# Expert weights in twelve loads, earlier bias rows, and moved filler matmuls in a three-stage fused kernel

**Profile.** One profiled execution on the slowest core, in us unless ns is written; L12 is line 12 of the kernel. 1 busy time (PEld: TensorE's weight loads), 2 busy tenths in 40 slices (PEclk: granted clock), 3 DMA queues, 4 the chain that ended last, 5 costly groups with the idle time before them and its releaser, 6 DMA issues. The chain is left out here.

```text
span 435.5 us, 10528 instructions
## 1 busy us (share of the span) xinstructions
PE 408.1 (94%) x2828; PEld 328.1 (75%) x2828; DVE 327.4 (75%) x1297; ACT 243.3 (56%) x987; POOL 217.3 (50%) x264
## 2 busy tenths in 40 slices
PE   7799999999999759989999999999899999999995
PEld 2477776767775359989999996467778888887873
DVE  6655767776765648777777761679999999999973
ACT  2323333333332335655566553787789998877775
POOL 3111454444535746666555553448787775452120
PEclk9857999999999999999999999999999999999999
DMA  7999911010100343352222213300000000000000
GB/s 245 300 411 411 363 50 33 24 33 19 38 20 30 93 106 98 87 166 65 74 74 66 70 57 98 121 2 2 2 1 8 8 8 13 8 9 12 9 14 24
DMA packets 25486, 35.64 MB, mean 82 GB/s; under 512 B 4382, under 2 KB 18308, under 8 KB 25172
## 3 DMA queue, kind: packets, MB, share of 16 engines
q1 hardware_dynamic: 20820, 26.04, 18.5%
q0 software_dynamic: 3504, 7.48, 5.4%
q10 hardware_dynamic: 1104, 1.45, 1.0%
HBM read 25.53 MB, written 9.42 MB: 80 GB/s over the span
## 5 line engine op out<-in xcount | busy, mean ns | idle before, releaser
L542 ACT ACTIVATE rT<-bank,wbuf 128x128 f32<-128x128 f32 x220 | 62.6, 368 | 49.2 <-PE bank L694 49.2
L694 PE MATMUL bank<-lower,onesb 128*128 128x512 bf16 x255 | 85.5, 407 | 2.7 <-POOL lower L370 2.1
L831 PEld LDWEIGHTS bank<-ident,wx 128*128 128x128 f32 x608 | 69.1, 141 | 23.5 <-issue 9.1
L426 POOL DMA_INDIRECT said<-tiles_a,rows_y x55 | 61.1, 1111 | 42.9 <-DVE rows_y L1160 36.4
L831 PE MATMUL bank<-ident,wx 128*128 128x128 f32 x608 | 78.8, 274 | 3.7 <-ACT wx L610 2.1
L493 ACT ACTIVATE sT<-bank 128x16 f32<-128x16 f32 x128 | 23.4, 183 | 85.5 <-PE bank L694 85.5
L694 PE MATMUL bank<-tiles_a,wbuf 128*128 128x128 f32 x440 | 58.5, 276 | 3.2 <-DVE tiles_a L1158 2.9
L694 PEld LDWEIGHTS bank<-gs,wpk 128*128 128x128 f32 x256 | 43.0, 211 | 21.7 <-DVE gs L1037 17.8
L694 PE MATMUL bank<-wbuf,rT 128*128 128x128 f32 x440 | 58.3, 275 | 0.6 <-ACT rT L542 0.6
L694 PEld LDWEIGHTS bank<-tiles_a,wbuf 128*128 128x128 f32 x440 | 53.4, 192 | 3.9 <-DVE tiles_a L1158 3.2
L694 PE MATMUL bank<-gs,wpk 128*128 128x16 f32 x256 | 50.5, 273 | 5.2 <-DVE gs L1037 4.0
(11 more groups left out here) (228 smaller groups left out, 823.1 us busy)
## 6 DMA issues: line engine op xcount, KB each, us to landing
wx<-in_wx SPq DMA_DIRECT2D x1, 12336.0 KB, 38.2
xin<-lists SPq DMA_DIRECT2D x55, 64.5 KB
wx<-in_b SPq DMA_DIRECT2D x1, 1536.0 KB, 42.8
ctxT<-in_ctxT SPq DMA_DIRECT2D x1, 1024.0 KB, 7.6
res_dram<-x SPq DMA_DIRECT2D x16, 64.0 KB, 1.5
x<-res_dram POOLq DMA_DIRECT2D x1, 1024.0 KB, 8.2
out<-x SPq DMA_DIRECT2D x16, 64.0 KB, 1.5
said<-tiles_a,rows_y POOLq DMA_INDIRECT x55
```

The source lines that it names most:

```text
L426: pool.indirect_dma_start(said[:, :], bass.IndirectOffsetOnAxis(ap=rows_y[:, o % 8:o % 8 + 1], axis=0), yS[:, o % 4, :], None).then_inc(st ...
L542: ins = s.activation(hT[:, j % 2, tcol(c)], bank[2 + j % 2][:, tcol(c)], ACT.Gelu, bias=wbuf[:, j % 3, W_B1 + c:W_B1 + c + 1])
L694: return nc.tensor.matmul(o, l, r, start=start, stop=stop, skip_group_check=True)
L831: return nc.tensor.matmul(o, i, ident[:], start=start, stop=True, is_transpose=True, skip_group_check=True)
```

**Starting point.**

- median of 3 runs: 438.09 us
- the profiled execution's own time: 437.18 us
- its span: 435.5 us
- TensorE busy: 408.1 us (94%)
- VectorE / ScalarE / GpSimd busy: 327.4 / 243.3 / 217.3 us
- steps of the scan: about 11.5 to 139 us
- first transpose of an expert tile: 153.5 us
- `x` back from DRAM in the expert loop: issued at 186.9 us
- granted TensorE clock 18 to 38 us: 0.50 of full speed
- granted clock 52 to 56 us, 96 to 100 us: 0.57, 0.59
- DMA share 20 to 52 us: 1.02 to 1.04

**Task.**

```python
x = x + scan_attention(layernorm(x), ctx)     # 128 steps, each needs the state of the step before
#   r = decay*r + ctx_t*ctx_t ; inp = (q_t*r) @ Wi.T + bi ; g = sigmoid(inp @ Wg.T + bg)
#   state = tanh((g*state + (1-g)*inp) @ A.T + inp @ Bm.T) ; out = state @ Wo.T + bo
x = x + moe(layernorm(x))                     # 24 experts, the best 2 of each token, gelu, D=128, F=512
x = x + cross_attention(layernorm(x), ctx, lengths)
x = x + (attention over 16 heads of each token, then 8 experts weighted by a softmax)
# x and ctx: 16 x 128 x 128, float32; the 2048 tokens are 16 tiles of 128
```

**Change tried.**

`wx` is loaded by twelve transfers of two experts each, and one for the second bias, each issued behind the store of a residual tile, where there was one transfer of 12.3 MB and one of 1.5 MB at the start; `LD_MOE` counts 18 transfers. The last bias rows (`bqkv`) are loaded ahead of GpSimd's ten fills instead of behind them. VectorE copies the weights of expert tiles 0 and 1 before it copies their inputs, after a wait for all scatters. The preparations for the last stage move to later tiles. In the scan, step k=1 of tiles 2 to 13 gets a filler (there was none), steps k=0 and k=1 of tiles 14 and 15 have one in place of two, and six fillers behind the scan move from step 2 to step 3.

```diff
--- before.py
+++ after.py
@@ -33,6 +33,7 @@
 LW = D + 1
 ZW = 4
 AHEAD, BEHIND = 2, 3
+LD_MOE = 5 + NE // 2 + 1
 
 
 W_NAMES = ("WiT", "WgT", "AT", "BmT", "Wo0T", "Win", "Wo1T", "Wo2T", "Wq", "Wo")
@@ -287,7 +288,7 @@
                 some = slice(Y_AT[g], Y_AT[g + 1])
                 eng.dma_start(yg[k][:, some, :], y[:, some, :]).then_inc(ld_y[g], 16)
 
-        DRAIN_FILL = {2: 6, 12: 6, 18: 4}
+        DRAIN_FILL = {3: 6, 12: 6, 18: 4}
         FIRST, STOP = -AHEAD * STEPS + 4, (TILES + BEHIND) * STEPS
 
 
@@ -310,12 +311,14 @@
             sp.dma_start(lens_i[:], a["lens"].to_broadcast([P, B])).then_inc(ld_moe, 16)
             sp.dma_start(bcb[:], a["bcb"].to_broadcast([P, D + NX])).then_inc(ld_moe, 16)
 
-            sp.dma_start(wx[:, :, 0:W_B2], a["wx"]).then_inc(ld_moe, 16)
-            sp.dma_start(wx[:, :, W_B2:WX], a["b2"].to_broadcast([P, NE, D])).then_inc(ld_moe, 16)
 
             for i in range(TILES):
                 sp.wait_ge(res_ok, i + 1)
                 sp.dma_start(res_dram[i * P:(i + 1) * P, :], x[:, i, :]).then_inc(st_res, 16)
+                if 2 * i < NE:
+                    sp.dma_start(wx[:, 2 * i:2 * i + 2, 0:W_B2], a["wx"][:, 2 * i:2 * i + 2, :]).then_inc(ld_moe, 16)
+                if 2 * i == NE:
+                    sp.dma_start(wx[:, :, W_B2:WX], a["b2"].to_broadcast([P, NE, D])).then_inc(ld_moe, 16)
 
             sp.wait_ge(k_made, 6)
             sp.wait_ge(endrow_ok, 1)
@@ -413,10 +416,10 @@
                     g.tensor_tensor(x[:, i, :], x[:, i, :], xn[:, i, :], ALU.add).then_inc(res_ok, 1)
             pool.wait_ge(k_made, 6)
             pool.wait_ge(endrow_ok, 1)
+            pool.wait_ge(p_o, TILES)
+            pool.dma_start(bqkv[:, 0:3 * D], a["bqkv"]).then_inc(ld_bqf, 16)
             for e in range(FILL_AT[2], FILL_AT[4]):
                 zero_fill(pool, e, st_zero[2] if e < FILL_AT[3] else st_rows)
-            pool.wait_ge(p_o, TILES)
-            pool.dma_start(bqkv[:, 0:3 * D], a["bqkv"]).then_inc(ld_bqf, 16)
 
             for j in range(NT + 4):
                 if j >= 4:
@@ -425,21 +428,21 @@
                     pool.wait_ge(rows_ok, o + 1)
                     pool.indirect_dma_start(said[:, :], bass.IndirectOffsetOnAxis(ap=rows_y[:, o % 8:o % 8 + 1], axis=0),
                                             yS[:, o % 4, :], None).then_inc(st_y[o % 4], 16)
-                if j == 12:
+                if j == 16:
                     pool.wait_ge(bq3, 1)
                     pool.dma_start(bq_dram.rearrange("k c -> (k c)").unsqueeze(0), bqkv3[:].rearrange("p k c -> p (k c)")).then_inc(st_dram, 16)
-                if j == 14:
+                if j == 18:
                     pool.wait_ge(st_dram, 16)
                     pool.wait_ge(rowsd_0, 1)
                     pool.dma_start(rowsd[0:3, 0:3 * D], bq_dram).then_inc(ld_bq, 16)
                     pool.dma_start(rowsd[0:3, 3 * D:4 * D], rows_dram[:, R_BO:R_BO + D]).then_inc(ld_bq, 16)
-                if j == 16:
+                if j == 20:
                     pool.wait_ge(st_res, 16 * TILES)
                     pool.dma_start(x[:], res_dram.rearrange("(t b) d -> t b d", b=B)).then_inc(ld_back, 16)
-                if j == 20:
+                if j == 26:
                     pool.wait_ge(routeT_ok, 1)
                     pool.dma_start(route_dram.rearrange("q (i p) -> (q i) p", p=P), routeT[:]).then_inc(st_dram, 16)
-                if j == 24:
+                if j == 30:
                     pool.wait_ge(st_dram, 32)
                     pool.dma_start(routeD[:], route_dram.rearrange("q (t b) -> t q b", b=B)).then_inc(ld_back, 16)
 
@@ -522,7 +525,7 @@
             act.wait_ge(endrow_ok, 1)
             for e in range(FILL_AT[1], FILL_AT[2]):
                 zero_fill(act, e, st_zero[1])
-            act.wait_ge(ld_moe, 112)
+            act.wait_ge(ld_moe, 16 * LD_MOE)
             act.wait_ge(ld_w, 16)
             act.wait_ge(p_wkv, 2)
             act.wait_ge(k_dve, 2)
@@ -710,10 +713,7 @@
 
                     pe.wait_ge(gs_ok, n + 1)
                     mm(bank[j % 2][:, k * B:(k + 1) * B], W("AT"), gs[:, n % 2, :], start=False, stop=False).then_inc(u_ok, 1)
-                    if j >= TILES - 2:
-                        keep_warm(2)
-                    elif k != 1 or j < 2:
-                        keep_warm()
+                    keep_warm(2 if j >= TILES - 2 and k > 1 else 1)
                 keep_warm(DRAIN_FILL.get(n - T, 0))
                 if k == 1 and (m := tile(j + 1)) is not None:
                     pe.wait_ge(retd, m + 1)
@@ -771,7 +771,7 @@
             pe.wait_ge(s_v, TILES)
             pe.wait_ge(ln1_t, TILES)
             pe.wait_ge(rank_ok, TILES)
-            pe.wait_ge(ld_moe, 112)
+            pe.wait_ge(ld_moe, 16 * LD_MOE)
             mm(bank[6][0:1, 2 * D:4 * D], bd, wkv[:, D:3 * D]).then_inc(p_wkv, 1)
             mm(bank[2][:, 0:2 * D], wkv[:, 0:D], wkv[:, D:3 * D]).then_inc(p_wkv, 1)
 
@@ -814,7 +814,7 @@
                 if k + 1 < NT:
                     hidden(k + 1)
                 yout(k)
-                if k == 6:
+                if k == 14:
 
                     pe.wait_ge(route_ok, 1)
                     pe.wait_ge(bq3, 1)
@@ -1173,10 +1173,11 @@
 
             bsum = bqkv[:, 3 * D:6 * D]
             dve.wait_ge(tab_ok, 1)
-            dve.wait_ge(ld_moe, 112)
+            dve.wait_ge(ld_moe, 16 * LD_MOE)
             copy_w(0)
+            dve.wait_ge(scattered, 16 * 2 * TILES)
+            copy_w(1)
             copy_in(0)
-            copy_w(1)
             copy_in(1)
             for j in range(2, NT + 2):
                 if j >= 3:
@@ -1185,7 +1186,7 @@
                     copy_in(j)
                     copy_w(j)
 
-                if j == 2:
+                if j == 8:
                     v.memset(rowsd, 0.0).then_inc(rowsd_0, 1)
                     v.tensor_scalar(bcb[:, D:D + NX], bcb[:, D:D + NX], -1.0, None, ALU.mult)
                     lens_ok = mark(v.tensor_copy(lens[:], lens_i[:]))
@@ -1194,23 +1195,23 @@
                     v.tensor_copy(bsum[:, 0:D], bqkv[:, 0:D])
                     dve.wait_ge(p_wkv, 2)
                     summed = mark(v.tensor_tensor(bsum[:, D:3 * D], bank[6][0:1, 2 * D:4 * D], bqkv[:, D:3 * D], ALU.add))
-                if j == 3:
+                if j == 9:
                     dve.wait_ge(dchain, summed)
                     chain(v.tensor_copy(bqkv3[:, 0, :], bsum))
                     summed = mark(v.tensor_tensor(bsum, bsum, bqkv3[:, 0, :], ALU.subtract))
-                if j == 4:
+                if j == 10:
                     dve.wait_ge(dchain, summed)
                     chain(v.tensor_copy(bqkv3[:, 1, :], bsum))
                     chain(v.tensor_tensor(bsum, bsum, bqkv3[:, 1, :], ALU.subtract))
                     v.tensor_copy(bqkv3[:, 2, :], bsum).then_inc(bq3, 1)
-                if j == 5:
+                if j == 13:
                     dve.wait_ge(mix_e, 1)
                     chain(v.tensor_scalar(mixs[:], mixe[:], 1.0, None, ALU.add))
                     routed = mark(v.reciprocal(route[:, 0, :], mixs[:]))
-                if j == 6:
+                if j == 14:
                     dve.wait_ge(dchain, routed)
                     v.tensor_tensor(route[:, 1, :], mixe[:], route[:, 0, :], ALU.mult).then_inc(route_ok, 1)
-                if j == 10:
+                if j == 18:
                     dve.wait_ge(p_route, 1)
                     v.tensor_copy(routeT[:], bank[7][0:2 * TILES, 0:P]).then_inc(routeT_ok, 1)
                 if (t := seq(j - 12)) is not None:
```

**Outcome.** Change in run time: -1.3%.

The changed kernel takes 432.51 us (median of 4 runs, 431.33 to 434.69) against 438.43 us before. The ratio is 0.9874, 95% interval 0.983 to 0.9918: 5.5 us faster by the ratio, 5.9 us by the medians. The profiled executions do not show all of it: 434.69 us after (the slowest of four) against 437.18 us before.

A forecast was written before the change was run, and what follows sets the result against it. Scan of 128 dependent steps, 55 expert tiles, then attention run in sequence; SyncE's queue becomes the expert stage's limit. Terms -1.1 - 0.9 + 0.3 - 0.7 = -2.4 us give 435.7 us, range 431.8 to 438.4.

The forecast's parts named there:

- a queue that becomes the next limit: Expert stage: SyncE issues one fill or load every 1.1 to 1.2 us, leaving about 1.1 us of 2.94 gained.
- The term of the fillers: Scan: twelve added fillers prevent one of two short half-clock stretches, near 52 and 96 us, 0.84 us each: -0.9 us.
- the long early stretch at half clock: Scan, 18 to 38 us: costs about 4 us, mostly stays, shortened a little without the weight traffic: -0.7 us.
- longer steps: Scan: the added fillers lengthen their steps, +0.3 us against the gain in clock.
- its way to the other side: Scan: fillers lengthen twelve steps by 0.21 us (+2.5), no half-clock stretch goes: 439.5 us; slower by over 0.3%: chance 0.10.
- the whole wait of 2.94 us for the bias rows: Expert stage, third tile: TensorE idles 2.94 us while VectorE waits 3.80 for bias rows behind ten fills; loading first removes it.
- the earlier copy of the second tile's weights: Expert stage start: gives nothing, since TensorE already runs its first two tiles back to back.
- The weights in twelve pieces: Scan: the pieces end long before the experts start and cost nothing; less early weight traffic shortens the long stretch, -0.7 us.
- an idle TensorE at 16.6 to 17.8 us: Before the long early half-clock stretch: idle from a late small transfer issued ahead of the weights; the stretch follows it.

**Why the direction was right and the gain larger than forecast.**

The change made the kernel 1.26% faster (interval 0.82% to 1.7%; 438.43 to 432.51 us). The forecast was 435.7 us, with a range that went down to 431.8. The direction held, and so did the two mechanisms that carry most of it, fillers that keep the clock and a queue that becomes the next limit. The term of the fillers was sized too small. The forecast's account of the long early stretch at half clock was not shown.

**Main cause: the fillers at step k=1 keep TensorE at full clock.** With these twelve fillers alone in the kernel before, the time fell by 0.69% (3.0 us, interval 0.31% to 1.08%). With all the filler edits taken out of the changed kernel, it was only 0.49% faster than before instead of 1.26%. The traces show how: between 40 and 140 us, three profiles with no filler at step k=1 have 2, 2 and 3 stretches at half clock (1.2 of 2.4 GHz) and the five with it have none. Tiles of the scan outside such stretches keep their length (7.35 against 7.34 us), so the fillers act through the clock. In the kernel before, a stretch lasts about 3.5 us and costs 0.86 us: three steps take 1.05 to 1.33 us in it instead of 0.88, and the steps behind it give a little back. Behind the scan the fillers at step k=1 keep nothing: a stretch at 148 to 151 us is in five of the eight profiles, that of the changed kernel among them, and TensorE waited for its next input behind it there anyway (0.73 us). The Trainium skill (TensorE: Matmul & The Clock Gate, Part 1: The HAM clock gate) says that the clock of the array is set by how busy TensorE has been recently. By that rule these fillers raise the clock; the traces agree, with 0 against 2 or 3 stretches.

**The step that was mis-sized.** The forecast priced a stretch at 0.84 us, four steps of 0.21 us more each. The size was right (0.86) by partly offsetting errors: three steps that lose 0.17 to 0.45 us each. But it let the fillers remove only one of two, and so wrote 0.9 us for the term that measured about 3.0. Both were gone, which is 1.72 us in the profiled pair. The profile also was a good execution to read from: the kernel before had a mean granted clock of 0.968 in it and of 0.961 over 21 later executions. At twice the missing share of the span that is 28 us at half clock in the profile and 34 us in the mean; the changed kernel's four executions had 17 us in the mean. Seventeen us less at half clock are worth 3.3 us at the forecast's price of 0.21 in 1.09 us, and about 4.3 us at the price of the two short stretches, 0.86 us for 3.4 us (estimates). The twelve fillers alone took about 10 us of half clock away (mean clock 0.964 to 0.975), worth about 2.5 us by the second price, close to the 3.0 measured. One trace shows one draw of such stretches, and the forecast took its count for the kernel's. The same page of the Trainium skill, in the same part, says that the window of activity runs freely and that the same kernel shows different counts of slow matmuls from run to run. The traces agree: two kernels with the same old fillers had their stretches near 52 and 96 us and near 94 and 118 us.

**The cost of the fillers was overrated.** The forecast added 0.3 us for longer steps, and its way to the other side 2.5 us. Tile 12, which got a filler, took 7.35 us instead of 7.34. At step k=1 of that tile VectorE's product takes 0.44 us before and 0.45 after, where those of the other steps take 0.17 or 0.18, and TensorE has room for a filler until it is done. The lighter steps of the last two tiles, which the forecast left out, gave 0.6 us in the traces (14.80 against 15.39 us).

**The expert stage: the limit was named rightly.** The forecast gave 1.1 us instead of the whole wait of 2.94 us for the bias rows, since SyncE issues fills and loads one by one. In the trace after, TensorE waits 0.50 us for the input that was issued at 176.74, behind the last fill, and takes it 1.84 us later. At that tile it has gained 1.1 us since the first transpose (26.00 against 27.10 us), just as forecast, and 1.2 us in the mean of four profiles with each order. With the stage put back in its old order the changed kernel took 434.59 us, 1.5 us more by the ratios, with intervals that overlap. From the first to the last transpose, four profiles with the old order took 105.8 us in the mean and four with the new one 105.0, but from the last tanh of the scan to the last transpose 122.3 and 122.0. So the term lies between 0.3 and 1.5 us. What the forecast did not see is the start of the stage: SyncE waited 0.3 to 2.0 us there for the last scatter with the old order and 1.1 to 1.8 with the new, and that this wait was 1.7 us after and 0.5 before took 1.44 us of the profiled pair's gain. Whether the new order lengthens it is open. A part of what one trace showed was chance: a wait of TensorE at the reload of the residual (1.27 us) came in one of four profiles with the old order. That the earlier copy of the second tile's weights brings nothing, as the forecast says, was not tried alone.

**The weights in twelve pieces: small, and not settled.** They were forecast to cost nothing themselves and to shorten the long early stretch by 0.7 us. With one load again, the changed kernel took 435.34 us, 1.3 us more by the ratios, with overlapping intervals. The early stretch lasts to between 38 and 40 us in five profiles and to between 29 and 32 us in three. It was long both with the whole traffic of 410 GB/s and with little of it (0 GB/s at 20 to 28 us), and short in both cases too, so the traffic does not decide it. Whether the pieces bring up to 1.3 us is open.

**Open: what starts the early stretch.** The forecast put it down to an idle TensorE at 16.6 to 17.8 us, held up by a late small transfer. When GpSimd awaited this transfer later, nothing changed (ratio to before 0.9875, against 0.9874), but TensorE then stood idle 0.87 and 0.51 us in nearly the same place, so the cause is neither shown nor refuted.

**What to carry to other kernels.**

In a stage with dependent steps, look for the emptiest step on TensorE in windows of a few us: a filler where the engine waits anyway costs nothing (here 0.01 us a tile) and may keep the clock. Compare the mean granted clock of many executions, and not only the profiled one, before you price what the clock costs. Where a wait is removed, look at once which queue is next to end last; here SyncE's own issues left 1.1 of the 2.94 us at the fourteenth tile. And look at the clock over the whole span: the changed kernel lost two stretches at half clock in the scan and had one behind it.

**What the hardware showed that was not expected.**

TensorE's clock fell with hardly an idle moment before it: in the kernel before, the longest wait of TensorE from 44 us until the fall at 52 us was 0.4 us, and the page counts it at least 90% busy there. All seven falls in the scan behind 40 us (three profiles) came within the four steps that follow a step k=1 without a filler. A saturated DMA, at a share of 1.02 and 410 GB/s, neither kept the clock down (it was full from 40 to 50 us) nor did its absence raise it (0.50 from 20 to 28 us at 0 GB/s). The executions of the kernel before differ in this by 0.951 to 0.973 in mean clock and by 434.01 to 441.27 us in time.
